# An unshared convolution and nearest-neighbour attention: another wait for GpSimd's second piece, and weight transfers from two queues into four buffers

**Profiler page.** How to read it: one execution, slowest core, us unless ns; L and a number is a source line. 1 busy time by engine, 2 the same in 40 slices (tenths; PEclk the granted TensorE clock), 3 DMA queues, 4 the chain that set the end, 5 groups by cost and what they waited for, 6 DMA issues and landing times. The chain is left out here.

```text
span 12171.7 us, 324380 instructions
## 1 busy us (share of the span) xinstructions
PE 9072.4 (75%) x114746; PEld 6462.8 (53%) x114746; DVE 10502.3 (86%) x23897; ACT 10171.9 (84%) x11576; POOL 3003.3 (25%) x1648
## 2 busy tenths in 40 slices
PE   2775567777787877777878787777777777778775
PEld 2564345555555555555555555555555555555543
DVE  1000599999999999999999999999999999999997
ACT  2332389999999999999999998999999999989986
POOL 0000022222222222222222222222222222222221
PEclk9888889999999999999999999999999999989998
DMA  9667710000000000000000000000000000000003
GB/s 153 171 165 176 253 27 17 16 17 17 16 17 16 17 13 8 16 16 17 17 16 17 17 16 17 16 17 16 17 16 4 17 16 17 17 16 17 17 4 130
DMA packets 267537, 480.54 MB, mean 39 GB/s; under 512 B 196964, under 2 KB 197348, under 8 KB 248356
## 3 DMA queue, kind: packets, MB, share of 16 engines
q1 hardware_dynamic: 261348, 407.82, 14.0%
q0 software_dynamic: 4608, 51.38, 1.2%
HBM read 353.59 MB, written 105.50 MB: 38 GB/s over the span
## 5 line engine op out<-in xcount | busy, mean ns | idle before, releaser
L820 POOL TENSOR_TENSOR masked<-masked,shares_a 128x784 f32<-128x784 f32 x1600 | 2982.6, 1864 | 7532.0 <-DVE doubts L1072 5131.4
L1066 DVE MAX8 found<-scores 128x8 f32<-128x224 f32 x11200 | 3470.8, 371 | 152.2 <-ACT scores L967 119.3
L875 PE MATMUL psum<-ident_a,masked 128*128 128x128 f32 x19200 | 2717.0, 286 | 867.0 <-ACT turned_sb L994 835.4
L875 PEld LDWEIGHTS psum<-ident_a,masked 128*128 128x128 f32 x19200 | 2428.6, 198 | 1368.8 <-issue 1368.5
L994 ACT ACTIVATE turned_sb<-psum 128x512 f32<-128x512 f32 (+1 forms) x5600 | 2953.0, 570 | 208.2 <-PE psum L873 116.9
L967 ACT ACTIVATE scores<-psum 128x1568 f32<-128x1568 f32 x1600 | 2376.9, 1486 | 665.1 <-DVE minus_top L1105 633.9
L1105 DVE CUSTOM_DVE_ANT_0 masked<-masked,scores 128x3136 f32<-128x3136 f32 x800 | 2722.0, 3403 | 0.2 <-DVE scores L1097 0.2
L979 ACT ACTIVATE masked<-masked,minus_top 128x3136 f32<-128x3136 f32 x800 | 2358.9, 2949 | 0.0
L959 ACT ACTIVATE masked<-shares_a,own 128x3136 f32<-128x3136 f32 x800 | 2328.3, 2910 | 1.0
L873 PE MATMUL psum<-ident_a,masked 128*128 128x128 f32 (+1 forms) x10400 | 1752.4, 284 | 556.6 <-ACT turned_sb L994 526.7
L873 PEld LDWEIGHTS psum<-ident_a,masked 128*128 128x128 f32 (+1 forms) x10400 | 1102.0, 139 | 1304.1 <-issue 1240.2
(11 more groups left out here) (136 smaller groups left out, 6219.6 us busy)
## 6 DMA issues: line engine op xcount, KB each, us to landing
w_in<-in_L_conv_weight_dram SPq DMA_DIRECT2D x784, 144.0 KB, 2.8
points<-unit SPq DMA_DIRECT2D x128, 392.0 KB
shares_a<-share SPq DMA_DIRECT2D x32, 1568.0 KB
windows<-xg SPq DMA_DIRECT2D x42, 928.0 KB, 11.3
xg<-padded SPq DMA_DIRECT2D x32, 406.0 KB, 17.0
table<-table_sb SPq DMA_DIRECT2D x32, 404.2 KB
rows<-table SPq DMA_DIRECT2D x32, 396.0 KB
x_in<-in_x_dram POOLq DMA_DIRECT2D x8, 1568.0 KB, 12.6
```

What stands on the lines that cost most here:

```text
L820: nc.gpsimd.tensor_tensor(m, m, shares[:, t.half, k * width:(k + 1) * width], ALU.add).then_inc(logits_ready, 1)
L875: last = nc.tensor.matmul(out, block, ident[:], start=True, stop=True)
L1066: n = step(nc.vector.max(found[:, t.par, c, :], scores[:, t.par, c * PART:(c + 1) * PART]))
```

**Old kernel.**

| what | value |
|---|---|
| time, median of 3 runs | 12179.54 us (12173.79 to 12186.09) |
| the profiled execution, time and span | 12173.41 us, 12171.7 us |
| busy share of PE, DVE, ACT, POOL | 75%, 86%, 84%, 25% |
| first and last turn of the convolution begin at | 203.8 us, 1136.0 us |
| DMA share and rate, 300 to 1100 us | 64%, 168 GB/s |
| weight transfer, from issue to landing (median) | 2.8 us |
| issue of a transfer on POOL (128 rows of input, first stage) | 527 ns |
| VectorE's operation that makes the flag | 128 ns |

**Task.**

```python
x = x + _L0_conv_ref(_gn(x), L0_conv_weight, L0_conv_bias)   # weight: (32 out, 3136 positions, 288)
x = x + _L1_conv_ref(_gn(x), ...)
# _L0_conv_ref
patches = _unfold(x, K, STRIDE, PAD).transpose(0, 2, 1)
out = jnp.einsum('bpi,opi->bop', patches, weight) + bias[None, :, :]
# _L1_conv_ref
p = p / jnp.maximum(jnp.linalg.norm(p, axis=1, keepdims=True), 1e-12)
_, nn_idx = jax.lax.top_k(-_pairwise_distance(p), 16)
nbr = pts[bidx, nn_idx]
logits = leaky_relu(cat([e, nbr @ W_emb + b_emb]) @ W_att + b_att, negative_slope=0.1)
agg = jnp.sum(nbr * softmax(logits, axis=2), axis=2)
y = relu(batch_norm(concat([pts, agg]) @ W_conv + b_conv)) + pts
```

**Modification.** The second piece of POOL's slope waits for `doubt_ready` (VectorE's count is made) and no longer for `doubts_in` (the flag is made). In the convolution the weights have four buffers with two semaphores each; SyncE issues the transfers of quarters 0 and 1, POOL those of quarters 2 and 3. SyncE's loops are written out, and it issues the windows of a row in the middle of the row before.

```diff
     SLOTS = 4
+    DEEP = 4
-        w_in = enter(nc.sbuf_tensor("w_in", [P, 2, SLOTS, IN_DIM], FP32))
+        w_in = enter(nc.sbuf_tensor("w_in", [P, DEEP, SLOTS, IN_DIM], FP32))
...
-        TURN_FREE, WT_FREE, MUL_FREE, COPY_FREE = 2 * SLOTS, SLOTS, 2 * W * PER, 2
+        GROUPS_PER_LAP = 2 * W // SLOTS // DEEP
+
+        TURN_FREE, WT_FREE, MUL_FREE, COPY_FREE = DEEP * SLOTS, SLOTS, 2 * W * PER, 2
...
+        def load_weights(engine, row, j, u, quarters, loaded):
+
+            first = row * W + j * (2 * SLOTS) + u * SLOTS
+            k, _ = deep(0, row % 2, j, u)
+
+            engine.wait_ge(turned, first + SLOTS)
+            for q in quarters:
+                at = (first + q * QN) * IN_DIM
+                engine.dma_start(w_in[C * q:C * (q + 1), k, :, :].rearrange("o s i -> o (s i)"),
+                                 weight_rows[:, at:at + SLOTS * IN_DIM]).then_inc(loaded[k], 16)
...
+            load_windows(0)
+            for row in range(QH):
+                for j in range(CHUNKS):
+                    if j == CHUNKS // 2 and row + 1 < QH:
+                        load_windows(row + 1)
+                    for u in range(2):
+                        load_weights(sp, row, j, u, (0, 1), w_loaded)
...
+            for row in range(QH):
+                for j in range(CHUNKS):
+                    for u in range(2):
+                        load_weights(pool, row, j, u, (2, 3), w_pooled)
...
-                pe.wait_ge(w_loaded[u], (row * CHUNKS + j) * (16 * PER) + 16 * PER)
+                k_in, lap = deep(t, r, j, u)
+                pe.wait_ge(w_loaded[k_in], lap * (8 * PER))
+                pe.wait_ge(w_pooled[k_in], lap * (8 * PER))
...
                     if k == 1:
-                        pool.wait_ge(doubts_in, t.count(1, 1))
+                        pool.wait_ge(doubt_ready, t.count(1, 1))
```

More of the change, by code:

```diff
@@ L153, in convolve @@
         win1 = enter(nc.semaphore("c_win1"))
-        w0 = enter(nc.semaphore("c_w0"))
-        w1 = enter(nc.semaphore("c_w1"))
+        w_loaded = [enter(nc.semaphore(f"c_w{k}")) for k in range(DEEP)]
+        w_pooled = [enter(nc.semaphore(f"c_wp{k}")) for k in range(DEEP)]
         turned = enter(nc.semaphore("c_turned"))
@@ L162, in convolve @@
         block = enter(nc.Block())
-        win_loaded, w_loaded = [win0, win1], [w0, w1]
+        win_loaded = [win0, win1]
         xg_rows = xg.rearrange("c h b w -> c h (b w)")
         weight_rows = weight.rearrange("o p i -> o (p i)")
-        TURN_FREE, WT_FREE, MUL_FREE, COPY_FREE = 2 * SLOTS, SLOTS, 2 * W * PER, 2
+        GROUPS_PER_LAP = 2 * W // SLOTS // DEEP
+        TURN_FREE, WT_FREE, MUL_FREE, COPY_FREE = DEEP * SLOTS, SLOTS, 2 * W * PER, 2
         def each_half(engine, body):
@@ L185, in each_half_written_out, with deep @@
                     row = t * 2 + r
-                    body(row, None, None, r, None)
+                    body(t, row, None, None, r, None)
                     for j in range(CHUNKS):
                         for u in range(2):
-                            body(row, row * W + (j * (2 * SLOTS) + u * SLOTS), j, r, u)
+                            body(t, row, row * W + (j * (2 * SLOTS) + u * SLOTS), j, r, u)
+        def deep(t, r, j, u):
+            n = (r * CHUNKS + j) * 2 + u
+            return n % DEEP, t * GROUPS_PER_LAP + (n // DEEP + 1)
@@ L192, in _ @@
         def _(sp):
[L193 to L206, removed]
@@ L208, in _, with load_windows @@
-            each_half(sp, body)
+            def load_windows(row):
+                sp.wait_ge(multiplied, row * (W * PER) + W * PER)
+                for k in range(K):
+                    sp.dma_start(windows[k:KC:K, row % 2, :, :],
+                                 xg_rows[:, bass.ds(row + k, PER, QH), :]).then_inc(win_loaded[row % 2], 16)
+            load_windows(0)
[5 more added lines that the diff above has]
+                        load_weights(sp, row, j, u, (0, 1), w_loaded)
@@ L234, in turn, with body @@
                 last.then_inc(turned, 1)
-            def body(row, before, j, r, u):
+            def body(t, row, before, j, r, u):
                 if u is None:
@@ L239, in body @@
                     return
-                pe.wait_ge(w_loaded[u], (row * CHUNKS + j) * (16 * PER) + 16 * PER)
+                k_in, lap = deep(t, r, j, u)
+                pe.wait_ge(w_loaded[k_in], lap * (8 * PER))
+                pe.wait_ge(w_pooled[k_in], lap * (8 * PER))
                 for s in range(AHEAD):
-                    turn(before, s, u)
+                    turn(before, s, k_in)
                 pe.wait_ge(copied, (row * CHUNKS + j) * 2 + (u + 1))
@@ L246, in body @@
                     if s + AHEAD < SLOTS:
-                        turn(before, s + AHEAD, u)
+                        turn(before, s + AHEAD, k_in)
                     pe.wait_ge(wt_ready, before + (s + 1 + WT_FREE))
```

**Outcome.** The kernel now needs 1.6% less time.

| | before | after |
|---|---|---|
| time, median | 12176.71 us (12173.79 to 12186.09) | 11978.37 us (11976.30 to 11980.37) |
| profiled span | 12171.7 us | 11978.4 us |
| convolution, first to last turn | 203.8 to 1136.0 = 932.2 us | 205.6 to 1084.8 = 879.2 us |
| attention, first to last tensor_scalar of the bar | 1554.6 to 12031.0 = 10476.4 us | 1507.8 to 11837.0 = 10329.2 us |

The ratio is 0.9836, with a 95% interval of 0.9819 to 0.9853. Between the two traces, 193 us apart, the convolution gave 53 us and attention 147 us; the rest of the kernel was 7 us longer.

What follows compares the result with a forecast made beforehand. Attention was taken as bound by VectorE, its gain capped by ScalarE's copy, and the convolution as held by TensorE's waits for weights. 12180 - 160 - 165 = about 11850 us, between 11740 and 11970 us 8 times in 10.

Steps and rivals of the forecast that it cites:

- POOL's piece held the tensor_scalar: Attention: VectorE's tensor_scalar on 128x1568 waits about 0.4 us for POOL's second piece; without it about 0.95 us, not 1.36.
- Only half of that gain reaches the end: Attention: of VectorE's 0.4 us, ScalarE's copy lets only about 0.2 us a tile through; 800 tiles give 160 us.
- The way to a slower kernel: Attention: POOL's earlier piece holds VectorE's reciprocal, 1.8 us a tile lost, 0.4 won, about 13100 us; slower given 0.06.
- The convolution would give 165 us: Convolution, whole stage: 165 us gained by removing most of TensorE's waits for weights, 191.4 us between 300 and 1100 us.
- Early windows, a second queue and four buffers would together remove the waits: Convolution: windows half a row ahead, a second queue and four buffers remove most weight waits, 14 us at each new row.

**Why the prediction was right in attention and wrong in the convolution.**

The main cause of the measured outcome: in attention VectorE's tensor_scalar on 128x1568 no longer waits for POOL (1.36 us before, 1.01 us after; attention 147 us shorter, where the medians of the whole kernel differ by 198 us). In the convolution four buffers ended the waits for weights (214 us before, none after the first), but TensorE then waited 152 us for its own instructions, where it had waited 14, and its own work took 24 us longer, much of it at the lower clock behind those stops, so that only 53 us were left.

- **POOL's piece held the tensor_scalar: right.** It took 1.36 us where POOL's piece lay over its first 0.52 us, and 1.01 us (0.95 us forecast) with the piece gone, in all 800 tiles. Before the change 785 of the 800 lay beside a piece, over it by 0.36 to 0.76 us, and all ended 0.83 to 0.85 us after the piece did. With this one wait changed alone the kernel took 12009.57 us beside 12170.92. By the Trainium skill, SBUF — State Buffer, section "Who interferes with whom", GpSimd's only port pair is VectorE's second, a tensor_scalar in a 2-port mode takes that pair, and whoever comes second blocks; the trace agrees, by the fixed time from the piece's end to the tensor_scalar's.
- **Only half of that gain reaches the end: right.** I had said that VectorE would win 0.4 us in a tile and ScalarE's copy would let through 0.2 us. The 800 tensor_scalars fell from 1079 to 808 us, 0.34 us each; attention became 147 us shorter, 0.18 us a tile, and 165 us, 0.21 us a tile, with this one wait changed alone; 160 us had been forecast. ScalarE's chain from the mask to the end of the copy was 6.78 us before (5005.40 to 5012.18) and 6.78 us after (5002.11 to 5008.89).
- **The way to a slower kernel, that POOL's earlier piece would hold VectorE's reciprocal: it didn't.** 795 of the 800 reciprocals now began while a piece was running, at the nearest 0.04 us behind its start, and none took more than 0.16 us; before it was 0.15 to 0.16 us.
- **The convolution would give 165 us: wrong, 53 us.** I took the waits for weights that I saw for time to be won. They did go, 214 us of them over the stage. The step that failed is that nothing else would take their place: I checked the transfers' rate and POOL's issues, and not the rate at which TensorE takes in its instructions, 16 KB in 3.7 us over the same DMA engines. Its waits for instructions grew by 138 us, and its own work by 24 us. With the transfers of the later weights left out TensorE still stopped for 81 us, in mid group and at the loop's return; with two thirds of the products left out, and so 0.4 of the instructions, the stops in mid group were gone and the stage took 775 us instead of 879. That figure also puts the forecast in doubt for another reason: 932 - 165 = 767 us is no more than this arrangement needed even with a third of TensorE's products, 120 us of it in waits for weights. How much of the 165 us the transfers alone would have allowed is open.
- **Early windows, a second queue and four buffers would together remove the waits: they did, but the buffers alone were enough and the other two were not.** Four buffers with the old place of the windows and one queue took 880 us in the stage; two buffers with early windows and two queues took 945 us, against 932 before the change. In that last kernel the waits for weights fell from 196 to 113 us and the longest only from 14.2 to 11.7, so the long wait at each row was above all a matter of how many groups of weights were in store, and less of which transfer stood ahead in the queue.

The 112 us between 165 and 53 explain most of the 128 us by which 11850 missed 11978. Another 13 us are attention, 147 for 160, and since attention varies by 18 us between traces of the same wait, these may be chance.

**What to carry to other kernels.**

A wait that ends an engine's idle time is worth at most the distance to the next limit; ask what the engine would wait for if that one were gone, its own instruction stream included when it runs thousands of short instructions while the DMA engines are full. A stop put down to "issue" in the middle of a group of like instructions, that ends soon after a packet of the instruction queue (here 1.2 to 1.7 us), is such a wait. Add up the waits over the whole stage and not over one window of both kernels, and look at the busy time too: here 76 us of waits less were worth 53 us, as the same matmuls took 24 us longer. And before two engines' work on a shared port is moved, look for the row that already shows the operation without the other engine beside it: here it gave the size in advance, and so did the 15 of 800 tiles in which POOL was not running (1.04 us).

**What the runs showed of the hardware that was not expected.**

- The DMA engines were full (1.01) at 251 to 254 GB/s while a row's windows and weights were moved, against a mean share of 65% over the stage of the kernel after: the mean hid it.
- A tensor_scalar of VectorE that began 0.36 to 0.76 us before POOL's tensor_tensor ended was done 0.83 to 0.85 us after that end, in all 785 such tiles before the change; by itself it took 1.01 us.
- TensorE has little in store: with packets 8 to 9 us apart, where 3.7 us were wanted, it stopped for up to 6.0 us, and it started again 1.2 to 1.7 us after a packet landed.
- An instruction packet itself was moved in about 1.1 us; it was late in starting, not slow. How it waits behind the data's packets no run here shows. Issuing the windows in three parts instead of one didn't help (874.8 against 879.2 us), and leaving out most of the weights did (12 instead of 30 long distances).
- POOL issued its weight transfers in 0.49 us each, and they landed in 3.4 us (median), as SyncE's did in 3.5 us.
